# Expert tiles of 64 rows, two experts side by side on the column halves of TensorE (second layer of a two-layer gated block)

### What is the reference?

```python
x = hidden_states.reshape(-1, H)                      # 2048 tokens, H = 256
probs = jax.nn.softmax(x @ router_w, axis=-1)         # 32 experts
topk_w, topk_idx = jax.lax.top_k(probs, 4)
topk_w = topk_w / jnp.sum(topk_w, axis=-1, keepdims=True)
combine = jnp.sum(jax.nn.one_hot(topk_idx, E) * topk_w[..., None], axis=1)
g = jnp.einsum('th,ehi->tei', x, w_gate)              # I = 192
u = jnp.einsum('th,ehi->tei', x, w_up)
eo = jnp.einsum('tei,eih->teh', silu(g) * u, w_down)
routed = jnp.einsum('te,teh->th', combine, eo)
sh = silu(x @ sh_gate) * (x @ sh_up) @ sh_down * sigmoid(x @ sh_gate_w)
return routed + sh
```

### What was edited?

Tiles have 64 rows. Two tiles, in general of different experts, form a pair that shares one 128-row token tile: member `u` uses stationary columns and output partitions 64u to 64u+63 of TensorE. 80 pairs are run. A pair needs the weights of two experts: ScalarE copies the gate and up block of member 0, VectorE that of member 1; SyncE loads two down blocks. There are three buffers of each pair of blocks. The routing counts tiles per expert by a shift in place of comparisons, and makes one list of experts per member.

```diff
-TT = 128
-TILES = -(-((B * S * TOPK + E1 * (TT - 1)) // TT) // 4) * 4
+TT, PT = 64, 128
+PAIRS = -(-(B * S * TOPK + E1 * (TT - 1)) // PT)
...
-            ch.link(nc.vector.tensor_tensor(over[:, :, :], count, edge[:, :, :], ALU.is_gt))
-            ch.link(nc.vector.tensor_reduce(ntiles[:, :], over[:, :, :], AX_X, ALU.add))
+            ch.link(nc.vector.tensor_scalar(whole[:, :], upto[:, B, :], float(TT - 1), None, ALU.add))
+            ch.link(nc.vector.tensor_scalar(tiled[:, :], whole[:, :], TT.bit_length() - 1, None, ALU.logical_shift_right))
+            ch.link(nc.vector.tensor_copy(ntiles[:, :], tiled[:, :]))
...
-    NBUF = 4
+    NBUF = 3
...
-        wt = [sb(f"wt{v}", [128, KD * 2 * F1]) for v in range(NBUF)]
-        wd = [sb(f"wd{v}", [FH, 2, D]) for v in range(NBUF)]
+        wt = [[sb(f"wt{v}_{u}", [128, KD * 2 * F1]) for u in range(2)] for v in range(NBUF)]
+        wd = [[sb(f"wd{v}_{u}", [FH, 2, D]) for u in range(2)] for v in range(NBUF)]
...
+        def half(u):
+            return slice(u * TT, (u + 1) * TT)
...
         def _(sp):
             def load_down(t):
-                e = sp.value_load(tile_expert[0:1, t:t + 1], min_val=0, max_val=E1 - 1)
-                sp.dma_start(wd[t % NBUF][:, :, :].rearrange("p k n -> p (k n)"),
-                             a["L1_down"][bass.ds(e, 1), :, :].rearrange("o p n -> p (o n)")).then_inc(wd_in[t % NBUF], 16)
+                for u in range(2):
+                    e = sp.value_load(tile_expert[0:1, u, t:t + 1], min_val=0, max_val=E1 - 1)
+                    sp.dma_start(wd[t % NBUF][u][:, :, :].rearrange("p k n -> p (k n)"),
+                                 a["L1_down"][bass.ds(e, 1), :, :].rearrange("o p n -> p (o n)")).then_inc(wd_in[t % NBUF], 16)
...
             def up(t):
-                pe.wait_ge(wt_sb, t + 1)
+                pe.wait_ge(wt0_sb, t + 1)
+                pe.wait_ge(wt1_sb, t + 1)
...
                 for k in range(KD):
-                    last = nc.tensor.matmul(GU[t % 2][:, 0:2 * F1], xT[t % 2][:, k, :],
-                                            wt[t % NBUF][:, k * 2 * F1:(k + 1) * 2 * F1], start=k == 0, stop=k == KD - 1)
+                    for u in range(2):
+                        last = nc.tensor.matmul(GU[t % 2][half(u), 0:2 * F1], xT[t % 2][:, k, half(u)],
+                                                wt[t % NBUF][u][:, k * 2 * F1:(k + 1) * 2 * F1], start=k == 0, stop=k == KD - 1)
...
                 for m in range(2):
-                    last = nc.tensor.matmul(Y[t % 2][:, 0:D], hidT[t % 2][:, m, :], wd[t % NBUF][:, m, :],
-                                            start=m == 0, stop=m == 1)
+                    for u in range(2):
+                        last = nc.tensor.matmul(Y[t % 2][half(u), 0:D], hidT[t % 2][:, m, half(u)], wd[t % NBUF][u][:, m, :],
+                                                start=m == 0, stop=m == 1)
...
         def _(dve):
+            def take_weights(t):
+                e = dve.value_load(tile_expert[0:1, 1, t:t + 1], min_val=0, max_val=E1 - 1)
+                if t >= NBUF:
+                    dve.wait_ge(gu_ps, t - NBUF + 1)
+                nc.vector.tensor_copy(wt[t % NBUF][1][:, :], wgu[:, bass.ds(e, 1), :].rearrange("p o n -> p (o n)")
+                                      ).then_inc(wt1_sb, 1)
...
+            dve.wait_ge(wgu_in, 16 * E1 // WGU_STEP)
             take_tokens(0)
             take_tokens(1)
+            for t in range(NBUF):
+                take_weights(t)
             gated(0)
             take_tokens(2)
             gated(1)
-            for t in range(TILES):
-                if t + 2 < TILES:
+            for t in range(PAIRS):
+                if t + 2 < PAIRS:
                     gated(t + 2)
-                if t + 3 < TILES:
+                if t + NBUF < PAIRS:
+                    take_weights(t + NBUF)
+                if t + 3 < PAIRS:
                     take_tokens(t + 3)
                 take_result(t)
```

More of the change, by code:

```diff
@@ L1526, in routing1_phase @@
         upto = sb("upto", [128, B + 1, E1])
-        edge = sb("edge", [128, E1, B * S // TT])
-        over = sb("over", [128, E1, B * S // TT])
+        whole = sb("whole", [128, E1], I32)
+        tiled = sb("tiled", [128, E1], I32)
         ntiles = sb("ntiles", [128, E1])
@@ L1539, in routing1_phase @@
         value = sb("value", [128, TOPK, B])
-        places = sb("places", [128, TT])
-        tiles = sb("tiles", [128, TILES])
+        places = sb("places", [128, PT])
+        tiles = sb("tiles", [128, PAIRS])
         at_place = [t[:, :, :].rearrange("p b e -> p (b e)").rearrange("p (k n) -> p k n", k=TOPK) for t in choice]
[L1543 to L1549, removed]
+        at_tile = [t[:, :, :].rearrange("p b e -> p (b e)")[:, 0:TOPK * PAIRS].rearrange("p (k n) -> p k n", k=TOPK)
+                   for t in (ex, mine, member, expert)]
+        found, empty = (t[:, :, :].rearrange("p b e -> p (b e)")[:, 0:PAIRS] for t in (before, totals))
+        clipped = sb("clipped", [128, PAIRS], I32)
+        tile_at = sb("tile_at", [128, 2])
+        done = sb("done", [128, 2, E1])
+        te = sb("te", [128, 2])
         (wr_in, w_in, xb_sb, xt_ps, xt0_sb, xt1_sb, l_ps, made, max_sb, ex_sb, sig_sb, mem_sb, cnt_ps, te_sb, te_ps,
@@ L1580, in _ @@
             iota(expert[:, :, :], [[0, B], [1, E1]])
[L1581 to L1584, removed]
+            iota(tile_at[:, :], [[1, 2]], 2)
+            iota(places[:, :], [[1, PT]])
+            iota(tiles[:, :], [[1, PAIRS]])
             iota(value[:, :, :], [[B * S, TOPK], [S, B]], 1, 1)
@@ L1588, in _ @@
             nc.gpsimd.memset(zeros[:, :], 0.0).then_inc(made, 1)
-            pool.wait_ge(made, 9)
+            pool.wait_ge(made, 8)
             nc.gpsimd.affine_select(out=earlier[:, :], in_=earlier[:, :], compare_op=ALU.is_gt, fill=0.0, base=0,
@@ L1661, in find @@
                 for k in range(TOPK):
-                    last = nc.tensor.matmul(MAP[:, 0:TILES], at_place[b % NMAP][:, k, :], at_tile[b % NMAP][:, k, :],
+                    last = nc.tensor.matmul(MAP[:, 0:PAIRS], at_place[b % NMAP][:, k, :], at_tile[b % NMAP][:, k, :],
                                             start=b == 0 and k == 0, stop=b == B - 1 and k == TOPK - 1)
@@ L1681, in _ @@
             up(1)
-            pe.wait_ge(made, 10)
+            pe.wait_ge(made, 9)
             pe.wait_ge(mem_sb, 1)
@@ L1689, in _ @@
             pe.wait_ge(te_sb, 1)
-            nc.tensor.matmul(TE[0:1, 0:128], te[:, :], r.ident[:, :], start=True, stop=True).then_inc(te_ps, 1)
+            for u in range(2):
+                last = nc.tensor.matmul(TE[0:1, u * 128:(u + 1) * 128], te[:, u:u + 1], r.ident[:, :], start=True, stop=True)
+            last.then_inc(te_ps, 1)
             down(1)
@@ L1750, in _ @@
             ch.link(last)
-            dve.wait_ge(made, 10)
+            dve.wait_ge(made, 9)
             ch.link(nc.vector.tensor_reduce(negmax[:, :], logits, AX_X, ALU.max, negate=True))
@@ L1786, in _ @@
                 ch.link(nc.vector.tensor_tensor(upto[:, b + 1, :], upto[:, b, :], totals[:, b, :], ALU.add))
-            count = upto[:, B, :].rearrange("p (e o) -> p e o", o=1).broadcast_to((128, E1, B * S // TT))
-            ch.link(nc.vector.tensor_tensor(over[:, :, :], count, edge[:, :, :], ALU.is_gt))
-            ch.link(nc.vector.tensor_reduce(ntiles[:, :], over[:, :, :], AX_X, ALU.add))
+            ch.link(nc.vector.tensor_scalar(whole[:, :], upto[:, B, :], float(TT - 1), None, ALU.add))
+            ch.link(nc.vector.tensor_scalar(tiled[:, :], whole[:, :], TT.bit_length() - 1, None, ALU.logical_shift_right))
+            ch.link(nc.vector.tensor_copy(ntiles[:, :], tiled[:, :]))
             ch.link(nc.vector.tensor_tensor_scan(ends[:, :], ntiles[:, :], zeros[:, :], 0.0, ALU.add, ALU.add))
-            ch.link(nc.vector.tensor_scalar(done[:, :], ends[:, :], tile_at[:, 0:1], None, ALU.is_le))
-            ch.link(nc.vector.tensor_reduce(te[:, :], done[:, :], AX_X, ALU.add))
+            for u in range(2):
+                last = nc.vector.tensor_scalar(done[:, u, :], ends[:, :], tile_at[:, u:u + 1], None, ALU.is_le)
+            ch.link(last)
+            ch.link(nc.vector.tensor_reduce(te[:, :], done[:, :, :], AX_X, ALU.add))
             nc.vector.tensor_scalar(te[:, :], te[:, :], float(E1 - 1), None, ALU.min).then_inc(te_sb, 1)
@@ L1804, in _ @@
             ch.link(nc.vector.tensor_copy(slot[:, :, :], slotf[:, :, :]))
-            nc.vector.tensor_scalar(parts[0][:, :, :], slot[:, :, :], TT.bit_length() - 1, None, ALU.logical_shift_right)
-            ch.link(nc.vector.tensor_scalar(parts[1][:, :, :], slot[:, :, :], TT - 1, None, ALU.bitwise_and))
+            nc.vector.tensor_scalar(parts[0][:, :, :], slot[:, :, :], PT.bit_length() - 1, None, ALU.logical_shift_right)
+            ch.link(nc.vector.tensor_scalar(parts[1][:, :, :], slot[:, :, :], PT - 1, None, ALU.bitwise_and))
             nc.vector.tensor_copy(tile_of[:, :, :], parts[0][:, :, :])
@@ L1820, in _ @@
```

(69 more changed lines are left out.)

### What does the profiler show before the change?

How to read it: one execution, slowest core, us unless ns; L and a number is a source line. 1 busy time by engine, 2 the same in 40 slices (tenths; PEclk the granted TensorE clock), 3 DMA queues, 4 the chain that set the end, 5 groups by cost and what they waited for, 6 DMA issues and landing times. The chain is left out here.

```text
span 1625.4 us, 25276 instructions
## 1 busy us (share of the span) xinstructions
PE 1377.6 (85%) x8408; PEld 1089.5 (67%) x8408; DVE 792.9 (49%) x1724; ACT 676.9 (42%) x1497; POOL 647.6 (40%) x609
## 2 busy tenths in 40 slices
PE   1888888544999999999999946999796989999980
PEld 0667676433889988889988844777563766666650
DVE  3544555164445444445444424666456634444436
ACT  0533444222555445555445423666321135555530
POOL 1111121004556666656666433221011147777750
PEclk9776677566999999999999977999878999999995
DMA  3222222334444554444554345510200035555537
GB/s 96 34 33 27 29 30 30 68 107 130 91 91 95 132 105 103 106 91 91 125 114 103 46 78 179 176 60 7 65 28 1 1 106 158 160 165 154 160 86 258
DMA packets 200720, 151.18 MB, mean 93 GB/s; under 512 B 112309, under 2 KB 168891, under 8 KB 200640
## 3 DMA queue, kind: packets, MB, share of 16 engines
q1 hardware_dynamic: 163264, 91.16, 19.9%
q0 software_dynamic: 35072, 56.93, 17.4%
q10 hardware_dynamic: 2304, 2.10, 0.4%
HBM read 112.37 MB, written 41.94 MB: 95 GB/s over the span
## 5 line engine op out<-in xcount | busy, mean ns | idle before, releaser
L1315 POOL DMA_INDIRECT x_dram<-e_y,rows x128 | 218.4, 1706 | 198.7 <-ACT e_y L1419 174.0
L1348 PE MATMUL bank<-e_xg_hi,e_w_hi 128*128 128x512 f32 x512 | 158.4, 391 | 0.0
L1348 PE MATMUL bank<-e_xg_hi,e_w_lo 128*128 128x512 f32 x512 | 157.9, 390 | 0.0
L1348 PE MATMUL bank<-e_xg_lo,e_w_hi 128*128 128x512 f32 x512 | 157.7, 389 | 0.0
L1307 POOL DMA_INDIRECT e_xtok<-xn_dram,rows x128 | 125.5, 981 | 75.2 <-issue 38.4
L1914 PE MATMUL bank<-e_wt,e_xT 128*128 128x384 f32 x384 | 148.6, 510 | 0.6 <-ACT e_wt L1958 0.6
L1453 DVE TENSOR_TENSOR e_hid<-e_sg,bank 128x512 f32<-128x512 f32 x128 | 88.0, 688 | 125.1 <-PE bank L1348 91.0
L1409 ACT CAST e_hidden_hi<-e_hid 128x512 fp32r<-128x512 f32 x128 | 79.5, 621 | 160.0 <-DVE e_hid L1453 160.0
L1456 DVE TENSOR_TENSOR e_hidden_lo<-e_hid,e_hidden_hi 128x512 fp32r<-128x512 f32 x128 | 88.6, 692 | 87.9 <-ACT e_hidden_hi L1409 87.9
L1890 POOL DMA_INDIRECT ys_dram<-e_yt,tile_dest x96 | 97.1, 1011 | 54.1 <-issue 34.2
L1348 PEld LDWEIGHTS bank<-e_xg_hi,e_w_lo 128*128 128x128 f32 x512 | 96.4, 188 | 20.3
(11 more groups left out here) (266 smaller groups left out, 2803.4 us busy)
## 6 DMA issues: line engine op xcount, KB each, us to landing
e_w<-in_L_ffn_w SPq DMA_DIRECT2D x48, 512.0 KB, 4.9
e_wd<-in_L_down SPq DMA_DIRECT2D x96, 192.0 KB, 2.8
wgu<-in_L_gate_up SPq DMA_DIRECT2D x8, 1536.0 KB, 7.0
c_y<-ys_dram SPq DMA_DIRECT2D x16, 512.0 KB, 7.8
X<-in_x SPq DMA_DIRECT2D x1, 2048.0 KB, 8.6
a_cT<-in_ctx_t POOLq DMA_DIRECT2D x16, 128.0 KB, 3.3
a_v_dram<-a_vtok SPq DMA_DIRECT2D x16, 128.0 KB, 3.6
a_vs<-a_v_dram SPq DMA_DIRECT2D x16, 128.0 KB, 3.1
```

Of the source, the lines that this page charges most:

```text
L1315: nc.gpsimd.indirect_dma_start(out=x_dram[:, :], out_offset=bass.IndirectOffsetOnAxis(ap=rows[:, e, q:q + 1], axis=0), in_=y[q][:, :], in_ ...
L1348: last = nc.tensor.matmul(bank[f % 2][:, :], w[:, k * F0 + f * 128:k * F0 + (f + 1) * 128], x[:, k, h * SLOTS:(h + 1) * SLOTS], start=(w, ...
```

### How long did it take before?

| what | before |
|---|---|
| time, median of 3 runs (lowest to highest) | 1625.55 us (1613.91 to 1634.62) |
| the profiled execution: its time, its span | 1627.34 us, 1625.4 us |
| mean granted TensorE clock over the span | 0.888 |
| busy: PE, PEld, DVE, ACT, POOL | 85%, 67%, 49%, 42%, 40% |
| second layer's expert tiles | from about 1312 to about 1575 us of the span |
| in 1400 to 1440 us, busy of 40: PE, PEld, DVE, ACT, POOL | 40.00, 26.67, 16.26, 20.86, 29.07 us |
| granted clock and DMA share in 1400 to 1440 us | 1.00, 0.54 |

### Did it help?

Change in run time: +2.6%.

| what | before | after |
|---|---|---|
| time, median (lowest to highest, 10 runs each) | 1625.94 us (1613.91 to 1634.62) | 1666.53 us (1661.45 to 1671.88) |
| ratio to before, 95% interval | | 1.0255 (1.0226 to 1.0284) |
| the profiled execution: span, granted clock | 1625.4 us, 0.888 | 1661.8 us, 0.892 |
| rounds; first to last `up` start; per round | 96; 258.6 us; 2.72 us | 80; 301.9 us; 3.82 us |

The change makes the kernel 2.5% slower. A round is one tile before and one pair after. The last row comes from the first and last start of the `up` matmuls (1315.3 and 1573.9 before, 1310.9 and 1612.8 after); divided by 95 and 79 steps it gives the time of a round.

The account below looks back on a forecast made before the run. The prediction took the loop through VectorE's product, new weights copy and token copy as the limit, 3.8 us a pair. It summed 1625.5 + 43 (stage) + 1 (prologue less routing) to about 1670 us, range 1630 to 1715 us.

Parts of the forecast that it names:

- the loop 0.1 us shorter: Expert stage before: the loop through up, gate, product and token copy has about 0.1 us to spare against TensorE's 2.72 us.
- the two halves overlap: TensorE's matmuls of a pair: both halves overlap like the attention's narrow matmuls, so a pair takes TensorE about a tile's time.
- The rival without overlap (1790 us): TensorE's halves do not overlap at all: up takes 3.06 us and the kernel about 1790 us; held unlikely.
- The rival that VectorE copies in 0.42 us: VectorE's weights copy takes half ScalarE's time, address read meanwhile: pair about 3.1 us, kernel 1614 us; no separate chance given.
- The added step: VectorE's weights copy between product and token copy: 0.31 us address plus 0.83 us copy, making the loop 3.8 us.
- 43 us were forecast: Expert stage: 80 pairs of 3.8 us take 304 us, 43 us more than before.
- Three copies ahead of the first product: Prologue: its three copies of weights add about 3 us.
- The routing was to give 2 us back: Routing ahead of the expert stage: being shorter, it gives back about 2 us.
- GpSimd was judged free: Expert stage: GpSimd's scatter, gather and idle time fill about 2.7 us a tile, below the new loop.
- The doubled down weights: Expert stage: twice the down weights, loaded three pairs ahead, should stay hidden.
- a dip of TensorE's clock: Expert stage: TensorE idles in each round, so its clock may dip; no size given.
- expected gain of 16 fewer rounds (44 us): Expert stage: with overlapping halves, 16 fewer rounds of 2.72 us would by themselves give 44 us.

### Why was the prediction right?

The main cause of the measured outcome: VectorE's new copy of weights, with the reading of its address, was put between its product and its copy of the tokens. There it stands inside a loop from one round to the next: the gate and up matmuls (up), ScalarE's activation (gate), VectorE's product, VectorE's token copy, next up. That loop had no slack before (2.72 us a tile), and with the copy it takes 3.82 us a pair. 80 rounds of 3.82 us are more than 96 of 2.72 us. Moving only the copy ahead of the product, into time in which VectorE idled, took the kernel from 1666.5 to 1601.9 us, below the 1625.9 us of before; letting VectorE in place of ScalarE do the copy, at that same place, in the otherwise unchanged kernel of tiles made that one 1714.2 us.

Point by point:

- The forecast took TensorE for what bounds the stage of before, with the loop 0.1 us shorter. The loop was not shorter. The 0.1 us between the end of the token copy and the next up, read as slack, is there also when TensorE stands idle for that copy (0.10 us, with VectorE's copy of weights put into the kernel of tiles). So the loop takes 2.72 us by itself. TensorE was busy 40.00 of 40 us too, and whether it needs as long on its own stays open.
- That the two halves overlap held: eight records in 1.51 us against four in 1.53 us. The rival without overlap (1790 us) did not come.
- The rival that VectorE copies in 0.42 us and that the address is read while it works did not come either: 0.56 us, and 0.40 us idle in front of it.
- The added step was priced from ScalarE's copy of the same block, 0.31 us for the address and 0.83 us for the copy. The sum came out near (3.76 us, rounded to 3.8, against 3.82 us measured), but its terms did not. VectorE copies the block in 0.56 us, 0.27 us less than taken. The address costs it 0.40 us idle, and 0.49 us a pair when taken away whole (with a fixed address the kernel took 1626.5 us). Another 0.15 us passes between the token copy and the next up, of which the forecast had nothing, and the 0.1 us of slack was wrongly taken off. That the errors cancelled is luck; where the copy stands, and that this makes the loop the limit, was reasoned and held. The Trainium skill, page "VectorE: DVE Perf Modes", section "What auto-detection actually checks", says that VectorE takes the mode 2×_2P for a single source when it and the destination are in SBUF, with outermost dimensions that are even or equal. The trace agrees in that VectorE's copy of 768 elements from SBUF took 0.56 us, while its copy of 512 elements from PSUM takes 0.69 us.
- The stage grew by 43.3 us from first to last up; 43 us were forecast.
- Three copies ahead of the first product were to cost 3 us and cost 1.1 us (from the copy that writes the list of token rows to the first up 11.9 us before, 13.0 us after). The routing was to give 2 us back and gave nothing (from its first normalisation to that list 135.0 us before, 135.8 us after). The tail after the last up was 2.5 us shorter, and the work ahead of the routing 6.3 us shorter in this pair of profiles, with no change of the program there: 43.3 + 1.1 + 0.8 - 2.5 - 6.3 = 36.4 us, the difference of the two spans. The medians differ by 40.6 us.
- GpSimd was judged free, and was: in 240 us of the stage its scatters waited 83.2 us for VectorE. The doubled down weights stayed hidden, as forecast: TensorE's down matmuls never stood idle for them.
- The forecast held a dip of TensorE's clock possible. It did not come: 1.00 was granted in every 40 us from 1320 to 1600 us, though TensorE was busy only 80% of them.

Where the expected gain of 16 fewer rounds (44 us) went: 31 us of it come back once both copies of weights stand ahead of the steps that feed the next up (1592.6 us against 1624.0 us for before on the same chip, ratio 0.9807, 0.9757 to 0.9857). Of the way there, moving VectorE's copy is worth 0.73 us a pair (3.82 to 3.09 us) and moving ScalarE's copy 0.20 us (3.09 to 2.89 us). By the code, the latter came into a loop of its own because three buffers in place of four make each copy due one round earlier, which the forecast overlooked; four buffers were not tried. Of the remaining 2.89 - 2.72 = 0.17 us a pair the halves account for 0.02 us at most: with each pair multiplied on the full width by one expert's weights a pair still took 2.87 us. In both kernels the loop through gate, product and token copy adds up to 2.87 us; on the full width only its last step differs from before, by 0.15 us. How much longer TensorE's own work is with halves than with the full width stays open, since that loop hides it.

### What carries over to other kernels?

Before giving an idle engine more work, find the loop from one round to the next and look at where in that engine's fixed order the work stands: VectorE was busy only 16 us in 40, but its free time did not lie between its product and its token copy. The same copy one place earlier in the list turned 2.5% slower into 1.5% faster. Count the reading of an address from memory as part of the operation, and when buffers go from four to three, check which copies are now due in the very next round.

### What did the runs show of the hardware?

An operation whose address is read from a tensor costs VectorE 0.4 us of idle time in front of a 0.56 us copy, and its removal gave 0.49 us a round; ScalarE idles 0.31 us for the same.

VectorE's copy of weights can hold up GpSimd's gather or scatter, and at some moments the other way round. Here are the gathers of three kernels, duration ns as lowest/median/highest: the kernel before, the kernel after, and the one with the fixed address, in which the gather starts inside the copy in nearly every round.

```profile
L1882 POOL DMA_INDIRECT xt<-xn_dram,tile_rows x90: 944/975/992, 1314.5 to 1565.0; - x90
```

```profile
L1890 POOL DMA_INDIRECT xt<-xn_dram,tile_rows x74: 944/1146/1201, 1309.0 to 1598.9; - x74
```

```profile
L1890 POOL DMA_INDIRECT xt<-xn_dram,tile_rows x74: 944/1216/1311, 1311.1 to 1563.6; - x74
```

The median gather grew by 0.17 and 0.24 us beside a copy of 0.56 and 0.55 us. When the copy started first, how much a gather or scatter grew depends on how much of the copy was left. With VectorE's copy moved ahead of its product, the scatters start inside it:

```profile
1440.39 0.56 DVE L2005 COPY e_wt<-wgu 128x768 f32 x1 [0.59 <-issue]
1440.61 1.23 POOL L1898 DMA_INDIRECT ys_dram<-e_yt,tile_dest  x1 [0.61 <-issue]
...
1443.38 0.56 DVE L2005 COPY e_wt<-wgu 128x768 f32 x1 [0.48 <-issue]
1443.70 1.12 POOL L1898 DMA_INDIRECT ys_dram<-e_yt,tile_dest  x1 [0.58 <-issue]
```

With 0.34 us of the copy left the scatter took 1.23 us in place of 1.01, and with 0.24 us left 1.12 us. In the four kernels in which that copy was moved or its address fixed, a gather or scatter began with more than 0.14 us of a copy left 195 times. In 191 of them it grew by what was left less 0.13 us (0.11 to 0.14), and where less was left it hardly grew (by 0.03 us at most). So it gets through its first 0.13 us and then stands still until the copy ends. The Trainium skill, page "SBUF — State Buffer", section "🔬 SBUF: two separate sides", calls the pair of ports that VectorE and GpSimd share an exclusive lock, with the loser fully blocked, and the trace agrees with its blocking here. The same section of the Trainium skill gives the pair to whoever starts first for the whole instruction. The traces differ there: in the kernel of tiles with VectorE's copy, a gather was running for 0.33 us when the copy started, the copy still took its 0.56 us, and it was the gather that took 1.01 us in place of 0.98. A running gather or scatter does hold up a copy that starts late in it: in the kernel after, the copy took 0.56 us as a median and 0.80 us at most, beside a gather that had run for 0.55 us. It cost the kernel after little, since GpSimd had slack and VectorE's copy took 571 ns in the mean.

The two halves of TensorE's columns overlap almost fully within one kind of matmul in float32: eight records of 384 columns take 1.51 us against 1.53 us for four on the full width, and eight of 256 columns 1.08 us against 1.03 us.
